# Pairs of the first 384 samples packed in four chunks instead of eight, and layer 2 of the last three sets on column strips

## What was changed

For units 0 to 23 the 32x32 matrix of a sample is folded: ScalarE copies columns 0 to 15 of all rows, and VectorE then overwrites, under a mask, those entries for which the pair (i, j+16) is wanted instead. The result, `packed`, has four chunks of 128 rows in place of eight, and the dense inputs are a fifth chunk of 16 rows. So a piece of layer 1 has five matmuls instead of eight. Each spread now takes 16 copies of 32x64 on ScalarE and 16 masked ones of 32x64 on VectorE, which wait for ScalarE's, in place of 8 of 32x128 on either. A second copy of the layer-1 weights, 1 MB, is loaded. In the last three sets layer 2 takes four matmuls with `h1T` stationary (64 or 32 samples) and 256 columns of weights moving, an eviction (`take_part2`) and two matmuls with the identity stack, in place of eight matmuls with weights stationary. The order of TensorE's work at the end changes with it.

```diff
+        def packed_slots(k, t, q, half):
+            at = UNIT * SPREADS[k][0] + 4 * SLOTS * t
+            cols = FIELDS // 2 * half + SLOTS_Q * q
+            src = gram_ps[k % 2][FIELDS * t:FIELDS * (t + 1), :, cols:cols + SLOTS_Q]
+            dst = packed[FIELDS * q:FIELDS * (q + 1), :, at:at + 4 * SLOTS]
+            return dst, src.rearrange("i g j -> i j g")
...
-                if n < JO // 2:
-                    for j in (2 * n, 2 * n + 1):
-                        sp.dma_start(w1[:, j, :], w1_in[:, j, :]).then_inc(w1_here, 16)
-                if n == JO // 2:
+                if n < SLOTS_Q:
+                    sp.dma_start(w1_packed[:, n, :], w1_packed_in[:, n, :]).then_inc(packed_here, 16)
+                elif n >= AT_ONCE:
+                    sp.dma_start(w1[:, n - AT_ONCE, :], w1_in[:, n - AT_ONCE, :]).then_inc(w1_here, 16)
+                if n == SLOTS_Q:
+                    sp.dma_start(w1_dense[:, :], w1_dense_in).then_inc(packed_here, 16)
                     sp.dma_start(w2[:, :, :], w2_in).then_inc(w2_here, 16)
...
+                if k < PACKED_SPREADS:
+                    for t in (2 * half, 2 * half + 1):
+                        for q in range(STRIPS):
+                            last = act.activation(*packed_slots(k, t, q, 0), ACT.Copy)
+                        last.then_inc(bases_done, 1)
+                    return
...
+            def take_part2(b):
+                act.wait_ge(part2_done, until(b, pair=1, quad=1) + 1)
+                act.activation(part2_sb[:, :], banks(b)[0][:, 0:HIDDEN2], ACT.Copy).then_inc(part2_act, 1)
...
             clip_h1(3)
+            take_part2(3)
             place_dots(8, 0)
             place_dots(8, 1)
             clip_h2(3)
+            take_part(4)
             take_y(3)
-            take_part(4)
             take_embT(UNITS - 1)
             clip_h1(4)
             place_dots(9, 0)
             place_dots(9, 1)
+            take_part2(4)
+            take_part(5)
             clip_h2(4)
-            take_part(5)
+            clip_h1(5)
             take_y(4)
-            clip_h1(5)
+            take_part2(5)
             clip_h2(5)
             take_y(5)
...
+                if k < PACKED_SPREADS:
+                    for t in (2 * half, 2 * half + 1):
+                        dve.wait_ge(bases_done, STRIPS * k + t + 1)
+                        for q in range(STRIPS):
+                            dst, src = packed_slots(k, t, q, 1)
+                            mask = above[FIELDS * q:FIELDS * (q + 1), :].unsqueeze(2)
+                            last = dve.copy_predicated(dst, mask.to_broadcast([FIELDS, SLOTS_Q, 4 * SLOTS]), src)
+                else:
+                    for q in range(STRIPS):
+                        last = spread(dve.tensor_copy, k, 2 + half, q)
...
-                for j in range(JO):
-                    last = pe.matmul(h1_ps(b, m), w1[:, j, P * m:P * (m + 1)], dots[:, j, columns(b)],
-                                     start=(j == 0), stop=(j == JO - 1))
-                last.then_inc(h1_done, 1)
+                for j in range(SLOTS_Q):
+                    pe.matmul(h1_ps(b, m), w1_packed[:, j, P * m:P * (m + 1)], packed[:, j, columns(b)],
+                              start=(j == 0), stop=False)
+                pe.matmul(h1_ps(b, m), w1_dense[:, P * m:P * (m + 1)], dense[:, columns(b)],
+                          start=False, stop=True).then_inc(h1_done, 1)
...
+            def layer2_strips(b):
+                n = UNIT * BATCHES[b][1]
+                strips = P // n
+                pe.wait_ge(h1_act, until(b + 1, dense=4, pair=1, quad=1))
+                if STYLE[b] == "quad":
+                    pe.wait_ge(h1_dve, until(b, quad=1) + 1)
+                for c in range(M1):
+                    t = c % strips
+                    last = pe.matmul(banks(b)[0][n * t:n * (t + 1), 0:HIDDEN2], h1T[:, c, 0:n], w2[:, c, :],
+                                     start=(c < strips), stop=(c >= M1 - strips))
+                last.then_inc(part2_done, 1)
+            def gather_strips2(b):
+                stack = ident2 if STYLE[b] == "pair" else ident4
+                pe.wait_ge(part2_act, until(b, pair=1, quad=1) + 1)
+                for m in range(M2):
+                    last = pe.matmul(h2_ps(b, m), part2_sb[:, P * m:P * (m + 1)], stack[:, :],
+                                     start=True, stop=True)
+                    if m == M2 - 1 or STYLE[b] == "quad":
+                        last.then_inc(h2_done, 1)
...
                 if u == 29:
+                    pe.wait_ge(w1_here, 16 * JO)
                     layer1_strips(3)
                 if u == 30:
                     gather_strips(3)
             u = UNITS - 1
             transposes(u, (0,))
+            layer2_strips(3)
             gram(u - 1)
-            layer2(3)
+            gather_strips2(3)
             transposes(u, (1,))
+            layer1_strips(4)
             layer3(3)
-            layer1_strips(4)
             transposes(u, (2,))
             gather_strips(4)
             gram(u)
-            layer2(4)
+            layer2_strips(4)
             layer1_strips(5)
+            gather_strips2(4)
+            gather_strips(5)
             layer3(4)
-            gather_strips(5)
-            layer2(5)
+            layer2_strips(5)
+            gather_strips2(5)
             layer3(5)
```

More of the change, by code:

```diff
@@ L49 @@
 PIECES = {8 * b_ + (10 if b_ == 0 else 9) + n_: (b_, n_) for b_ in range(3) for n_ in range(6)}
+PACKED = SAMPLES - UNIT * 8
+PACKED_SPREADS = 6
+SLOTS_Q = FIELDS // 2 // STRIPS
 SINGLE = [(UNITS - 2, 0)]
@@ L70, in spreads_until, with build_program @@
     return sum(1 for first, n in SPREADS if first + n <= u)
-def build_program(nc, tables, ids, single_ids, picked_ids, slot_rows, picked_tables, dense_t, w1_in, b1_in, w2_in, b2_in, w3_in, y_out):
+def build_program(nc, tables, ids, single_ids, picked_ids, slot_rows, picked_tables, w1_packed_in,
+                  w1_dense_in, above_in, dense_t, w1_in, b1_in, w2_in, b2_in, w3_in, y_out):
     from contextlib import ExitStack
@@ L110, in build_program @@
         embT = sbuf("embT", [P, HELD, CHUNKS, UNIT, FIELDS])
-        dots = sbuf("dots", [P, JO, SAMPLES])
+        dots = sbuf("dots", [P, JO, SAMPLES - PACKED])
+        packed = sbuf("packed", [P, SLOTS_Q, PACKED])
+        dense = sbuf("dense", [DENSE, PACKED])
+        above = sbuf("above", [P, SLOTS_Q], int32)
+        w1_packed = sbuf("w1_packed", [P, SLOTS_Q, HIDDEN1])
+        w1_dense = sbuf("w1_dense", [DENSE, HIDDEN1])
         ident = sbuf("ident", [P, P])
@@ L121, in build_program @@
         part_sb = sbuf("part_sb", [P, HIDDEN1])
+        part2_sb = sbuf("part2_sb", [P, HIDDEN2])
         h1T = sbuf("h1T", [P, M1, P])
@@ L133, in build_program @@
         w1_here = sem("w1_here")
+        packed_here = sem("packed_here")
+        above_here = sem("above_here")
+        bases_done = sem("bases_done")
         w2_here = sem("w2_here")
@@ L165, in build_program @@
         h1_dve = sem("h1_dve")
+        part2_done = sem("part2_done")
+        part2_act = sem("part2_act")
         h2_done = sem("h2_done")
@@ L199, in columns @@
             first, n = BATCHES[b]
-            return slice(UNIT * first, UNIT * (first + n))
+            at = UNIT * first - (0 if STYLE[b] == "dense" else PACKED)
+            return slice(at, at + UNIT * n)
+        def packed_slots(k, t, q, half):
[4 more added lines that the diff above has]
+            return dst, src.rearrange("i g j -> i j g")
         def spread(copy, k, t, q, *args):
@@ L207, in spread @@
             src = gram_ps[k % 2][FIELDS * t:FIELDS * (t + 1), 0:n_slots, JO * q + skip:JO * (q + 1)]
-            at = UNIT * first + n_slots * t
+            at = UNIT * first - PACKED + n_slots * t
             dst = dots[FIELDS * q:FIELDS * (q + 1), skip:JO, at:at + n_slots]
@@ L239, in _ @@
             sp.wait_ge(emb_here[0][1], 16)
-            sp.dma_start(dots[0:FIELDS, 0, :], dense_t).then_inc(dense_here, 16)
+            sp.dma_start(dots[0:FIELDS, 0, :], dense_t[:, PACKED:]).then_inc(dense_here, 16)
+            sp.dma_start(dense[:, :], dense_t[0:DENSE, 0:PACKED]).then_inc(dense_here, 16)
             load_table(1)
@@ L282, in _ @@
         def _(act):
-            for s, dst, src in ((w3_here, w3, w3_in), (b1_here, b1, b1_in), (b2_here, b2, b2_in)):
+            for s, dst, src in ((above_here, above, above_in), (w3_here, w3, w3_in), (b1_here, b1, b1_in), (b2_here, b2, b2_in)):
                 act.dma_start(dst[:, :], src).then_inc(s, 16)
@@ L453, in place_dots @@
                 dve.wait_ge(gram_done, first + n)
-                for q in range(STRIPS):
-                    last = spread(dve.tensor_copy, k, 2 + half, q)
+                if k < PACKED_SPREADS:
[8 more added lines that the diff above has]
+                        last = spread(dve.tensor_copy, k, 2 + half, q)
                 if half == 1:
@@ L476, in _ @@
             dve.wait_ge(slot_row_here, 16)
```

(22 more changed lines are left out.)

## The computation

```python
e = jnp.stack([tbl_0[ids[:, 0]], ..., tbl_31[ids[:, 31]]], axis=1)      # 512 x 32 x 256
dots = jnp.einsum('bnd,bmd->bnm', e, e); z = dots[:, iu, ju]             # pairs i < j: 512 x 496
h = jnp.concatenate([z, dense_ctx], axis=1)                             # 512 x 512
h = jnp.maximum(h @ W_top1 + b_top1, 0.0)                               # 512 x 512
h = jnp.maximum(h @ W_top2 + b_top2, 0.0)                               # 512 x 256
y = h @ W_top3                                                          # 512 x 1
```

## Where the time went without the edit

| what | before |
|---|---|
| median of 3 runs | 169.11 us |
| profiled execution, its own time | 170.24 us |
| its span in the trace | 168.4 us |
| TensorE (PE) busy | 138.7 us (82%) |
| GpSimd (POOL) busy, all gathers | 108.3 us (64%), 111 gathers |
| VectorE (DVE), ScalarE (ACT) busy | 89.2 us, 74.2 us |
| layer 1 pieces of sets 0 to 2 (L569), PE | 24.2 us, 192 records for 96 matmuls |
| copies of the dot products (L210), DVE and ACT | 20.9 us x80, 19.4 us x80 |
| chain of waits, by engine | PE 53%, POOL 25%, issue 9%, DMA 6%, DVE 3%, ACT 2% |

### Profiler output for the unedited kernel

One profiled execution on the slowest core, in us unless ns is written; L12 is line 12 of the kernel. 1 busy time (PEld: TensorE's weight loads), 2 busy tenths in 40 slices (PEclk: granted clock), 3 DMA queues, 4 the chain that ended last, 5 costly groups with the idle time before them and its releaser, 6 DMA issues.

```text
span 168.4 us, 7065 instructions
## 1 busy us (share of the span) xinstructions
PE 138.7 (82%) x2944; PEld 123.2 (73%) x2944; DVE 89.2 (53%) x245; ACT 74.2 (44%) x180; POOL 108.3 (64%) x116
## 2 busy tenths in 40 slices
PE   0042989829988892999999997999977999997995
PEld 0032978729978791999999986999866899476874
DVE  2098567718987594734974028218247138053531
ACT  0062347218662581532853336228335236176441
POOL 3777777777777777777777777777777777200000
PEclk9999999996999999599999999999999999999998
DMA  3956998897969678683433433433433333200000
GB/s 41 279 190 223 372 379 254 289 376 203 350 236 257 240 193 307 144 346 101 121 95 99 123 101 103 122 99 103 120 97 106 117 100 109 82 6 4 4 0 0
DMA packets 9987, 27.34 MB, mean 162 GB/s; under 512 B 2914, under 2 KB 4195, under 8 KB 8932
## 3 DMA queue, kind: packets, MB, share of 16 engines
q0 software_dynamic: 5328, 14.56, 28.2%
q1 hardware_dynamic: 4196, 12.33, 22.0%
q10 hardware_dynamic: 432, 0.00, 0.1%
HBM read 26.88 MB, written 0.00 MB: 160 GB/s over the span
## 4 chain that ended last, share of the span: by engine, by line
PE 53%; POOL 25%; issue 9%; DMA 6%; DVE 3%; ACT 2%; ACTq 0%
POOL emb L276 25%; PE mlp_ps L569 14%; PE gram_ps L530 9%; PE embT_ps L513 8%; PE mlp_ps L544 8%; DMA emb<-in_tables,rows 5%; PE mlp_ps L616 5%; PE embT_ps L616 2%; PE embT_ps L589 2%; DVE dots L210 2%; PE mlp_ps L581 2%; DMA ids_sb<-in_ids 1%; PE embT_ps L603 1%; ACT dots L210 1%; PE mlp_ps L628 1%
## 5 line engine op out<-in xcount | busy, mean ns | idle before, releaser
L276 POOL DMA_INDIRECT emb<-in_tables,rows x111 | 107.8, 971 | 35.4 <-issue 32.3
L513 PE MATMUL embT_ps<-ident,emb 128*128 128x128 f32 x222 | 32.6, 283 | 19.6 <-DMA emb<-in_tables,rows 19.6
L217 DVE COPY embT<-embT_ps 128x512 f32<-128x512 f32 (+1 forms) x32 | 20.0, 624 | 52.3 <-PE embT_ps L513 52.1
L513 PEld LDWEIGHTS embT_ps<-ident,emb 128*128 128x128 f32 x222 | 26.0, 146 | 21.9 <-issue 11.2
L544 PE MATMUL mlp_ps<-onehot,high 128*128 128x256 f32 x128 | 36.8, 319 | 3.9 <-DVE low L437 3.8
L544 PE MATMUL mlp_ps<-onehot,low 128*128 128x256 f32 x128 | 34.7, 303 | 0.0
L544 PEld LDWEIGHTS mlp_ps<-onehot,high 128*128 128x128 f32 x128 | 27.3, 213 | 5.2 <-DVE low L437 4.3
L530 PE MATMUL gram_ps<-embT 128*32 128x32 f32 x2048 | 27.4, 201 | 1.0 <-issue 0.9
L530 PEld LDWEIGHTS gram_ps<-embT 128*32 128x32 f32 x2048 | 23.0, 111 | 7.2 <-issue 6.3
L544 PEld LDWEIGHTS mlp_ps<-onehot,low 128*128 128x128 f32 x128 | 27.4, 214 | 0.0
L217 ACT ACTIVATE embT<-embT_ps 128x512 f32<-128x512 f32 (+1 forms) x32 | 17.5, 546 | 19.5 <-PE embT_ps L513 19.3
(11 more groups left out here) (39 smaller groups left out, 48.5 us busy)
## 6 DMA issues: line engine op xcount, KB each, us to landing
raw<-in_tables SPq DMA_DIRECT2D x8, 1024.0 KB, 8.0
w<-in_w SPq DMA_DIRECT2D x8, 256.0 KB
emb_single<-in_tables SPq DMA_DIRECT2D x128, 1.0 KB
emb<-in_tables,rows POOLq DMA_INDIRECT x111, 4.0
picked_sb<-in_picked_ids SPq DMA_DIRECT2D x8, 128.0 KB, 5.5
w<-in_w SPq DMA_DIRECT2D x1, 512.0 KB
ids_sb<-in_ids SPq DMA_DIRECT2D x1, 68.0 KB, 2.0
dots<-in_dense_t SPq DMA_DIRECT2D x1, 64.0 KB, 2.6
```

What stands on the lines that cost most here:

```text
L217: return copy(dst, src, *args)
L276: pool.indirect_dma_start(emb[:, u % RING, g, :], None, tables, bass.IndirectOffsetOnAxis(rows[:, g, u:u + 1], 0),).then_inc(emb_here[u % ...
L513: last = pe.transpose(embT_ps[u % 2][c][:, g, :], src[:, P * c:P * (c + 1)], ident[:, :])
```

## Measured

Slower: a run takes 3.7% more time than it did.

| what | before | after |
|---|---|---|
| median | 169.5 us (4 runs, 168.47 to 170.7) | 177.29 us (4 runs, 175.65 to 179.53) |
| profiled execution, its own time | 170.24 us | 175.65 us |
| its span in the trace | 168.4 us | 173.9 us |
| TensorE busy | 138.7 us | 136.8 us |
| VectorE, ScalarE busy | 89.2, 74.2 us | 96.7, 83.1 us |

Ratio of after to before 1.0366, 95% interval 1.0242 to 1.0489: slower. The ratio leaves two of the four runs out, 178.75 and 179.53 us, in which the mean granted clock was lower still.

A forecast was written before the change was run, and what follows sets the result against it. TensorE's chain of waits was taken as the bound, its loop savings limited by GpSimd's gathers landing. The terms -0.8 + 0.45 + 0.2 + 0.2 us gave about 0; slightly above, 169.2 us was predicted, range 167.4 to 171.0.

The forecast's parts named there:

- what TensorE saves in the loop ends at the landing of the rows: Loop up to unit 29: of roughly 9 us saved on TensorE, only 0.8 us counts, down to the gathered rows' landing.
- The 2.8 us to landing: Unit 29's last gather: starts at 137.52 us and its rows are there 2.8 us later, at about 140.3 us.
- the longer way: From a spread to its first layer-1 piece: masked copies behind plain ones add an estimated 2 us for set 2.
- made good by shorter pieces before unit 29: Pieces after set 2's spread: their shorter matmuls win back the estimated 2 us of extra copying before unit 29.
- A piece was to save 0.75 us: Layer-1 pieces in the loop: three matmuls of eight saved in each of twelve pieces, roughly 9 us in all.
- strongest way to a slower kernel: Dear masked copies delay units 25 to 29, or tail waits lower TensorE's clock: 171.5 us; slower by over 1%: 0.23.
- The tail: From layer 1 of set 3 to the end: losses of 0.45, 0.2 and 0.2 us, 0.85 us together.
- Layer 1 of set 4 was to wait: Tail: 1.55 us of copies behind unit 30's products start it 0.45 us later, counted from set 3's layer 1 end.
- sets 4 and 5: End of the tail: the shorter layer 2 gains nothing and the last one has an extra eviction, about 0.2 us lost.

## Review

### Why the prediction was wrong

The prediction was 169.2 us, range 167.4 to 171.0, within 1% as the likeliest. The median was 177.29 us (175.65 to 179.53), and the ratio to the kernel before 1.0366, that is 3.7% slower. The trace explained here is that of the execution of 175.65 us.

**The main cause.** The folded matrix of a spread takes 16 plain copies on ScalarE and 16 masked ones on VectorE, one step behind, where it took 8 on each engine side by side. From the last dot product of a spread to the first layer-1 piece that reads it the way grew from 2.4 to 4.8 us, in set 1 and again in set 2. TensorE has nothing else to do there in its fixed order, so it waited 3.7 and 2.5 us where it had waited 1.1 and 1.0, and behind either wait its clock fell to half. With the packing alone, the old tail kept, the kernel was 4.2% slower than before; with the new tail alone 0.1% faster (interval -0.5 to +0.4%); with the short pieces and the new tail but only half of the plain copies on each engine and no masked ones, 0.5% slower (0.0 to 1.0%). With the masked copies beside the plain ones the way was still 3.9 us: 0.9 of the 2.4 us is the step behind, 1.5 us the number of copies.

**Right: what TensorE saves in the loop ends at the landing of the rows.** In the changed kernel this never came to bear, since TensorE was too late to wait for rows after 100 us. It showed with the masked copies left out and the plain ones shared by both engines: TensorE waited 0.9, 1.3 and 0.7 us for gathered rows in units 26, 27 and 29, and layer 1 of set 3 started only 0.5 us earlier than before; 0.8 us was predicted. The 2.8 us to landing on which the 0.8 us rests did not hold there: unit 29's last rows came 3.8 us after a gather that was itself issued 0.7 us earlier, so the nearness of 0.5 to 0.8 is partly chance.

**Right in size, counted once: the longer way.** The prediction gave an estimate of 2 us more from a spread to its first piece, for set 2; it was 2.4 us. Set 1 lost the same, which the prediction did not count.

**The step that failed: "made good by shorter pieces before unit 29".** By it the longer way stood in the sum at nothing, and layer 1 of set 3 was to start 0.8 us earlier; it started 5.1 us later. Beside the set that was not counted, three things were mis-sized in it.

- A piece was to save 0.75 us. Counted from its start to the next transposes, it took 1.89 us before and 1.50 us after: 0.39 us saved. The four matmuls with 128 rows took 1.09 us, 0.27 each (the eight before 0.24 each), but the fifth, with only the 16 dense rows, 0.41 us. The Trainium skill's TensorE: Matmul & The Clock Gate, under Why this matters for your kernels, has a single matmul of 32 rows take as long as one of 128. The trace agrees that few rows save nothing, and has the 16-row one longer still. Nor did all of the 0.39 us bring layer 2 nearer: with the masked copies left out and the plain ones shared, set 1 took 0.8 us less from its first piece to its layer 2, not 4 x 0.39, as the transposes and dot products between the pieces took 0.8 us longer in all.
- ScalarE, at the 16 copies of the next spread, clipped set 1's last piece late, and layer 2 of set 1 waited 0.9 us.
- Behind each long wait TensorE's granted clock fell to 0.50, that is from 2.4 to 1.2 GHz, at 109 to 111 us and at 136 to 138 us; the four matmuls of the second piece then took 1.40 us in set 1 and 2.03 us in set 2, in place of 1.16. Before the change these waits were about 1 us and were followed by a clock of 1.00. With extra matmuls in the waits, and nothing else changed, the clock stayed at 1.00, and the ratio fell from 1.0366 to 1.0114. In the profiled executions 2.3 us of the two stretches were the clock's. The same page of the Trainium skill, Part 1, has the array's clock follow how busy the engine has lately been; the falls behind these two waits agree; a fall at 168 us with the packing alone, behind waits of 0.65 us at most, does not show it.

The sum by the trace, start to start up to layer 1 of set 3: 0.4 us that were there before set 1's copies, 2 x 2.4 us of longer way, 1.2 us more from set 1's first piece to its layer 2, 1.1 us less from there to set 2's copies, 0.2 us less from set 2's first piece on: 5.1 us. In the two stretches of pieces the clock cost 2.3 us and the late clip 0.9 us, so the eight shorter pieces gave back 2.2 us there, not 8 x 0.39. The 1.1 us is mostly a pause of 0.9 us, put down to `issue`, that TensorE made ahead of set 2's copies before the change; after it the pause is 0.4 us and lies within the wait for them.

**The other side, as it was named.** The prediction's strongest way to a slower kernel gave 171.5 us, for masked copies that cost much more than plain ones or for a lower clock in the tail. A masked copy of 32x64 on VectorE took 224 ns, a plain one of the same shape 225 ns on VectorE and 215 ns on ScalarE: not dear each, but twice as many. That halving a copy saves so little is in the Trainium skill's VectorE: DVE Perf Modes, section on the TRN2 errata: a copy out of PSUM has a fixed part of 120 cycles on VectorE at 0.96 GHz and 172 on ScalarE at 1.2 GHz. By that page an estimate for 64 elements is 192 and 197 ns, for 128 elements 258 and 250 ns. The traces have 225 and 215 ns, and for 32x128 292 and 266 ns: the same shape, a little above it. The clock did fall, but ahead of the tail.

**The tail: a smaller loss, and not where it was predicted.** From layer 1 of set 3 to the end a loss of 0.85 us was predicted; 0.3 us was measured. Layer 1 of set 4 was to wait for 1.55 us of copies behind unit 30's products and start 0.45 us later (its rows give about 0.3 us). Those copies belong to set 5; set 4's had been done, and its layer 1 came 0.3 us earlier relative to set 3's. What was lost lies behind the start of layer 1 of set 5, 6.3 us to the end in place of 5.7, where the last layer 2 waits 0.4 us for its clip and 0.5 us for its eviction; 0.2 us had been put down for sets 4 and 5.

### What to carry to other kernels

Packing that makes matmuls fewer is paid for on the engines that pack: count the copies on the way from the last producer to the first consumer, at their fixed cost each, and ask what the consumer can do meanwhile in its fixed order. A step that lies on every set's way counts once a set. And price a new wait of TensorE with what follows it: here the matmuls behind the waits ran at half the clock, which cost about as much again as one of the two longer ways.

### What the runs showed of the hardware

- The length of one wait did not tell whether the clock would fall. In the seven profiled executions, from 30 us on, it fell in or behind each of the 13 waits of 2.4 us and more that they show. With shorter ones it went either way: it fell with 1.54 us (masked copies beside the plain ones) and 1.73 us (packing alone, old tail), and stayed at 1.00 with 1.60, 1.82 and 2.20 us. Behind most waits of 1.0 to 1.4 us it stayed at 1.00, but with the packing alone it fell after one of 1.14 us (0.50 at 70 to 72 us), and with extra matmuls in the later waits after one of 1.10 us (0.54 at 50 to 52 us). With the packing alone it was also 0.63 and 0.52 at 168 to 172 us, where the longest waits in the 10 us before were 0.65 and 0.38 us; what set that off stays open. Nor did it come back at the same pace: it was down some 3 to 4 us after the changed kernel's waits, and from 104 to 115 us after a wait of 2.5 us with the masked copies beside the plain ones. So shortening a wait need not buy back the clock.
- A matmul with 16 rows behind four with 128, in one accumulation, took 0.41 us against 0.27 us for each of those. Its two records start 0.20 and 0.22 us after the record before them, where the records of 128 rows start 0.11 us apart, and the weights of its first record are loaded no earlier than that record starts.
- Plain copies on ScalarE and masked ones on VectorE took 81% and 77% of the time of a plain copy of twice the columns on the same engine (215 to 266 ns, 224 to 292 ns); on VectorE the mask cost nothing (224 ns with it, 225 ns without).
- Gathers of the same size took unequal times to land: from 128 to 146 us the median from issue to landing was 2.8 us in the kernel before and in the change, the longest 3.4 and 3.7 us.
